# A graph network's last node update, done tile by tile inside the last edge pass instead of in a stage of its own

## The diff under test

The update stage is removed. While the pass is in turn k, tile k-3 is updated: ACT copies its sums and its transposed x out to small tiles, PE does its four products at the end of the turn's first half, and the moments, scalings and the residual are put as single instructions between the parts of DVE's steps, over this turn and the next ones. ACT's square root and DVE's reciprocal replace POOL's power, and DVE adds beta instead of POOL. Each tile is stored by itself; its node degrees come from a DRAM copy, 128 at a time. The last four tiles are done as one batch behind the last group. To free a PSUM bank for the node products, both groups' sums now share one bank, and PE sums a group in two halves: one between the first four and the last four edge products, one behind the turning of the next edge attributes. DVE makes the one-hot columns in the middle of adding the rows instead of ahead of it. A test of the group bases adds one more round of the pass to the count of rounds where a tile would be taken too early.

```diff
-                        sp.dma_start(degrow[0:1, :], sums[ONE:ONE + 1, 1, 0:NP]).then_inc(s_deg, 16)
+                        sp.dma_start(degs[:, :], sums[ONE:ONE + 1, 1, 0:NP]).then_inc(s_deg, 16)
...
-            QB, TB, AB, BETA = range(4), 4, (5, 6), 7
+        def sum_pass1(rows, ebuf, eaT, s, hid, hot, prod, var, std, rstd, one, end):
+            QB, TB, AB, NODE, CONST = range(4), 4, 5, 6, 7
...
+            LASTS = range(NI - 1 - LAGT, NT)
+            nodes = banks[NODE][:, 0:C]
...
+                    def store(t):
+                        sp.wait_ge(s_y, t + 1)
+                        sp.dma_start(out[bass.ds(t * P, P), :], y[:]).then_inc(s_out, 16)
+                    def load_degrees(t):
+                        need(sp, s_A, t)
+                        sp.dma_start(degt[:], degs[:, bass.ds(t * P, P)]).then_inc(s_deg, 16)
...
                 @block.gpsimd
                 def _(pool):
-                    @each(pool, NG // 2)
+                    @each(pool, NI)
                     def _(i):
                         for u in range(2):
                             pool.wait_ge(s_idx[u], 16 * i + 16)
                             need(pool, s_s, G // 2 * (2 * i + u - 1))
                             gather(tab3, rows, u, RW, idx, s_rows)
+                    for b in range(2):
+                        pool.wait_ge(e_ve, b + 1)
+                        nc.gpsimd.tensor_tensor(out=rs4[:], in0=ve4[:], in1=halfs[:, 0:5], op=ALU.pow).then_inc(e_rs, 1)
...
-                def products(pe, k, u):
+                def products(pe, k, u, half):
                     g = 2 * k + u
                     pe.wait_ge(s_eaTsb, g + 1)
-                    for j in range(G):
+                    for j in range(half * G // 2, (half + 1) * G // 2):
                         if j % 2 == 0:
...
-                def sum_group(pe, k, u):
+                def sum_group(pe, k, u, h):
                     g = 2 * k + u
-                    pe.wait_ge(s_act, 2 * g + 2)
-                    pe.wait_ge(s_hot, g + 1)
-                    need(pe, s_add[u], k)
+                    if h == 0:
+                        pe.wait_ge(s_act, 2 * g + 2)
+                        pe.wait_ge(s_hot, g + 1)
+                        need(pe, s_add[1 - u], k + u)
+                    for j in range(G):
+                        last = nc.tensor.matmul(banks[AB][:, h * WIN:(h + 1) * WIN],
+                                                hid[u][:, j, h * P:(h + 1) * P], hot[u][:, j, :],
+                                                start=j == 0, stop=j == G - 1)
+                    if h == HH - 1:
+                        last.then_inc(s_sum[u], 1)
+                def node_products(to, deg, x, sum_of):
+                    nc.tensor.matmul(to, deg, b2Wu[:], start=True, stop=False)
+                    nc.tensor.matmul(to, x, Wua[:], start=False, stop=False)
                     for h in range(HH):
-                        for j in range(G):
-                            last = nc.tensor.matmul(banks[AB[u]][:, h * WIN:(h + 1) * WIN],
-                                                    hid[u][:, j, h * P:(h + 1) * P], hot[u][:, j, :],
-                                                    start=j == 0, stop=j == G - 1)
-                    last.then_inc(s_sum[u], 1)
+                        last = nc.tensor.matmul(to, sum_of(h), W2Wu[:, h, :], start=False, stop=h == HH - 1)
+                    return last
+                def update_products(pe, t):
+                    pe.wait_ge(s_cp, t + 1)
+                    pe.wait_ge(s_deg, 16 * t + 16)
+                    need(pe, s_w1, t)
+                    node_products(nodes, degt[:], x1t[:], lambda h: sumT[:, h, :]).then_inc(s_A, 1)
+                def pe_turn(pe, k):
+                    first = isinstance(k, int)
+                    for u in range(2):
+                        products(pe, k, u, 0)
+                        if not (first and k < 1):
+                            sum_group(pe, k - 1, u, 0)
+                        products(pe, k, u, 1)
+                        if not (first and k == NI - 1 and u == 1):
+                            turn_edges(pe, k + u, 1 - u)
+                        if not (first and k < 1):
+                            sum_group(pe, k - 1, u, 1)
+                        if u == 0 and not (first and (k < LAGT or k == NI - 1)):
+                            update_products(pe, k - LAGT)
...
+                    for u in range(2):
+                        for h in range(HH):
+                            sum_group(pe, NI - 1, u, h)
+                    pe.wait_ge(s_add[1], NI)
+                    pe.wait_ge(s_w1, NI - LAGT - 1)
+                    pe.wait_ge(e_deg, 16)
+                    for k, t in enumerate(LASTS):
+                        at = slice(t * P, (t + 1) * P)
+                        last = node_products(banks[NODE][:, k * C:(k + 1) * C], deg3[:, k * P:(k + 1) * P], x1T[:, t, :],
+                                             lambda h: sums[:, h, at])
+                    last.then_inc(e_A, 1)
...
+                def copy_tile(act, t):
+                    act.wait_ge(s_add[1], t + 2)
+                    need(act, s_A, t)
+                    nc.scalar.copy(sumT[:], sums[:, :, bass.ds(t * P, P)])
+                    nc.scalar.copy(x1t[:], x1T[:, bass.ds(t, 1), :].rearrange("p t c -> p (t c)")).then_inc(s_cp, 1)
+                def node_deviation(act, t):
+                    act.wait_ge(s_ag, t + 1)
+                    n = 1 if isinstance(t, int) and t == 0 else 2
+                    nc.scalar.activation(sd[:, 0:n], ag[:, 0:n, 1], ACT.Sqrt, bias=epsb[:]).then_inc(s_sd, 1)
+                def normalized(act, t):
+                    act.wait_ge(s_sh, t + 1)
+                    need(act, s_out, 16 * t)
+                    nc.scalar.activation(y[:], u2[:], ACT.Identity, bias=sh[:], scale=rs[:, 1:2]).then_inc(s_y, 1)
+                def node_gelu(act, t):
+                    act.wait_ge(s_w, t + 1)
+                    nc.scalar.activation(w[:], w[:], ACT.Gelu).then_inc(s_gl, 1)
+                def act_turn(act, k):
+                    first = isinstance(k, int)
+                    t = k - LAGT
+                    begins = not first or 0 <= t < LASTS[0]
+                    has = lambda n: not first or t >= n
+                    for u in range(2):
+                        if u == 1 and has(2):
+                            normalized(act, t - 2)
+                        if not (first and k == NI - 1 and u == 1):
+                            keep_turned(act, k + u, 1 - u)
+                        if u == 0 and begins:
+                            copy_tile(act, t)
+                        if not (first and k + u < 1):
+                            gelu(act, k - 1 + u, 1 - u)
+                        if u == 0 and has(1):
+                            node_gelu(act, t - 1)
+                        deviation(act, k, u)
+                        if u == 1 and begins:
+                            node_deviation(act, t)
...
+                    piece(0)
...
+                def residual(v, t):
+                    v.wait_ge(s_gl, t + 1)
+                    need(v, s_y, t)
+                    nc.vector.scalar_tensor_tensor(out=u2[:], in0=x1s[:, bass.ds(t, 1), :].rearrange("p t c -> p (t c)"),
+                                                   scalar=2.0, in1=w[:], op0=ALU.mult, op1=ALU.add).then_inc(s_u2, 1)
+                def second_stats(v, t):
+                    v.wait_ge(s_u2, t + 1)
+                    nc.vector.bn_stats(st[:, 1, :], u2[:]).then_inc(s_b2, 1)
+                def second_moments(v, t):
+                    v.wait_ge(s_b2, t + 1)
+                    nc.vector.nop(nofuse=True)
+                    nc.vector.bn_aggr(ag[:, 1, :], st[:, 1, :])
+                def first_stats(v, t):
+                    v.wait_ge(s_A, t + 1)
+                    nc.vector.bn_stats(st[:, 0, :], nodes).then_inc(s_b1, 1)
+                def first_moments(v, t):
+                    v.wait_ge(s_b1, t + 1)
+                    nc.vector.nop(nofuse=True)
+                    nc.vector.bn_aggr(ag[:, 0, :], st[:, 0, :]).then_inc(s_ag, 1)
+                def roots(v, t):
+                    v.wait_ge(s_sd, t + 1)
+                    n = 1 if isinstance(t, int) and t == 0 else 2
+                    nc.vector.reciprocal(rs[:, 0:n], sd[:, 0:n]).then_inc(s_rs, 1)
+                def shift(v, t):
+                    v.wait_ge(s_rs, t + 2)
+                    nc.vector.scalar_tensor_tensor(out=sh[:], in0=ag[:, 1, 0:1], scalar=-1.0, in1=rs[:, 1:2], op0=ALU.mult,
+                                                   op1=ALU.mult).then_inc(s_sh, 1)
+                def by_gamma(v, t):
+                    v.wait_ge(s_rs, t + 1)
+                    nc.vector.scalar_tensor_tensor(out=w[:], in0=nodes, scalar=rs[:, 0:1], in1=gub[:],
+                                                   op0=ALU.mult, op1=ALU.mult).then_inc(s_w1, 1)
+                def plus_beta(v, t):
```

(186 more changed lines are left out.)

132 lines of the change are left out of this document (3 added, 129 removed).

## What the kernel has to compute

```python
# layer 0 gives x (SAGE convolutions, residual, layer norm); then layer 1, row = src, col = dst (sorted):
msg_in = concat([x[row], edge_attr], -1)                 # 100000 x (128 + 32)
h   = gelu(layernorm(msg_in @ W1 + b1, g1, be1))         # hidden 256
msg = h @ W2 + b2
agg = segment_sum(msg, col, num_segments=6250)
u   = gelu(layernorm(concat([x, agg], -1) @ Wu + bu, gu, beu))
out = layernorm(x + (u + x))                             # without gamma and beta
```

## The kernel as it stood

| | before |
|---|---|
| median of 3 runs | 2059.95 us (2055.02 to 2069.92) |
| profiled execution: its time, its span | 2061.85 us, 2060.1 us |
| DVE busy, share of the span | 1687.5 us, 82% |
| PE busy, share of the span | 1578.8 us, 77% |
| POOL busy, share of the span | 1423.1 us, 69% |
| ACT busy, share of the span | 1236.2 us, 60% |
| first and last adding of the even groups' sums (a turn apart each, 48 turns) | 951.9 us, 1936.1 us |
| last adding of sums begins / first fill product of the update stage | 1941.33 us / 1945.42 us |
| one tile's products in the update stage, first batch / last batches | 2.30 us / 1.28 us |
| one POOL power over 128x4 / over 128x8 | 1.02 us / 1.65 us |
| on DVE: one aggregate of moments / one residual over 128x128 | 0.158 us / 0.28 us |
| last store issued / end of the span | 2056.34 us / 2060.1 us |

### One profiled run, no edit

How to read it: one execution, slowest core, us unless ns; L and a number is a source line. 1 busy time by engine, 2 the same in 40 slices (tenths; PEclk the granted TensorE clock), 3 DMA queues, 4 the chain that set the end, 5 groups by cost and what they waited for, 6 DMA issues and landing times. The chain is left out here.

```text
span 2060.1 us, 49873 instructions
## 1 busy us (share of the span) xinstructions
PE 1578.8 (77%) x14090; PEld 1195.2 (58%) x14090; DVE 1687.5 (82%) x6236; ACT 1236.2 (60%) x1890; POOL 1423.1 (69%) x1413
## 2 busy tenths in 40 slices
PE   6888888869888886756777777777777777777796
PEld 5565556656565564534556656556566556566574
DVE  6898989939899996648888888888888888888546
ACT  2788989929899896334555545545555555555313
POOL 2577777727777776557777777777777777777235
PEclk7899999959999998667888888888888888888868
DMA  4100111110011110234444444444444444444101
GB/s 115 17 14 13 15 16 14 14 20 14 13 15 15 16 14 12 70 113 132 128 125 128 128 125 131 130 124 131 124 130 128 125 130 130 125 131 131 38 16 48
DMA packets 122036, 157.44 MB, mean 76 GB/s; under 512 B 59084, under 2 KB 95137, under 8 KB 121859
## 3 DMA queue, kind: packets, MB, share of 16 engines
q0 software_dynamic: 53504, 124.22, 23.6%
q1 hardware_dynamic: 67276, 30.72, 5.7%
q10 hardware_dynamic: 1078, 0.33, 0.1%
HBM read 143.09 MB, written 12.06 MB: 75 GB/s over the span
## 5 line engine op out<-in xcount | busy, mean ns | idle before, releaser
L676 POOL DMA_INDIRECT rows<-tab_x,idx x784 | 755.7, 964 | 267.2 <-issue 234.1
L894 ACT CAST counts<-banks 128x600 bf16<-128x600 f32 x1080 | 629.2, 705 | 77.4 <-PE banks L863 73.7
L863 PE MATMUL banks<-comp_hot,lo_hot 128*128 128x300 bf16 x2160 | 461.9, 299 | 78.2 <-DVE comp_hot L903 61.2
L1279 PE MATMUL banks<-WQ,eaT 32*128 32x289 f32 x1568 | 236.4, 507 | 280.1 <-DVE s L1369 278.7
L903 DVE TENSOR_SCALAR comp_hot<-wide,comp 128x600 bf16<-128x600 f16 x1080 | 398.0, 368 | 0.4 <-issue 0.4
L676 POOL DMA_INDIRECT rows<-tab_p,idx x248 | 279.1, 1125 | 126.7 <-issue 75.3
L1369 DVE TENSOR_TENSOR s<-rows,banks 128x578 f32<-128x578 f32 x392 | 279.9, 752 | 71.5 <-DMA rows<-tab_x,idx 41.5
L1383 DVE SCALAR_TENSOR_TENSOR hid<-s,rstd,bank 128x256 f32<-128x256 f32 x784 | 337.4, 472 | 0.0
L676 POOL DMA_INDIRECT rows<-tab_h,idx x248 | 279.7, 1128 | 80.8 <-issue 75.0
L1279 PEld LDWEIGHTS banks<-WQ,eaT 32*128 32x128 f32 x1568 | 101.2, 202 | 370.2 <-DVE s L1369 356.1
L1335 ACT ACTIVATE hid<-hid 128x1024 f32<-128x1024 f32 x196 | 207.2, 1057 | 174.2 <-DVE hid L1383 174.2
(11 more groups left out here) (252 smaller groups left out, 1576.3 us busy)
## 6 DMA issues: line engine op xcount, KB each, us to landing
ebuf<-in_edge_attr SPq DMA_DIRECT2D x98, 128.0 KB
rows<-tab_x,idx POOLq DMA_INDIRECT x784
tab_x<-n_tab SPq DMA_DIRECT2D x12, 578.0 KB, 3.8
rows<-tab_p,idx POOLq DMA_INDIRECT x248, 2.5
rows<-tab_h,idx POOLq DMA_INDIRECT x248, 2.7
out<-n_y SPq DMA_DIRECT2D x12, 256.0 KB, 2.3
idx<-in_src SPq DMA_DIRECT2D x160, 4.0 KB, 1.6
tab_p<-table SPq DMA_DIRECT2D x3, 256.0 KB, 3.2
```

What stands on the lines that cost most here:

```text
L676: nc.gpsimd.indirect_dma_start(out=rows[u][:, j, :], out_offset=None, in_=table[:, :], in_offset=bass.IndirectOffsetOnAxis(ap=idx[u][:, j: ...
L863: last = nc.tensor.matmul(Z[slot][:, b * 512:b * 512 + HB], lo_hot[oh][:], comp_hot[oh][:, b * HB:(b + 1) * HB], start=True, stop=True)
L894: nc.scalar.copy(to.rearrange("p (b a) w -> p b a w", b=2), of.rearrange("p b (a w) -> p b a w", w=W)).then_inc(f_act, 1)
L1279: nc.tensor.matmul(banks[QB[j % len(QB)]][:, 0:RW], eaT[u][q * EC:(q + 1) * EC, h, :], WQ[q * EC:(q + 1) * EC, :], start=True, stop=True). ...
```

## On the chip

Run time went up by 3.7%.

The changed kernel takes 2138.01 us (median of 4 runs, 2131.37 to 2140.14) against 2057.96 us before (the three runs above and a fourth): a ratio of 1.037, with a 95% interval of 1.033 to 1.041. The profiled execution took 2137.65 us, its span 2135.9 us.

A forecast was written before the change was run, and what follows sets the result against it. POOL's sixteen gathers were taken to keep a turn from falling below about 20.3 us, with DVE nearly level. The sum was 2060 - 85 (stage removed) + 30 (longer turns) = 2005 us, range 1978 to 2040 us.

The forecast's parts named there:

- DVE's waits for the products and gathered rows: In the last edge pass, DVE's waits ahead of the row additions were to stay at 1.1 us a turn.
- DVE's wait for the sums: In the last edge pass, DVE's wait of 1.45 us a turn for PE's sums should nearly go.
- the update's steps on DVE: Per tile in the pass, about 2.1 us of added DVE work; a turn grows by 0.6 to 0.7 us.
- the stage that was removed: Behind the pass, 118 us with its gap; some 33 us stay for the last four tiles, about 85 us given back.
- the strongest way to the other side: In the pass, waiting small steps and delayed second four products add 2 us or more a turn; about 2068 us.
- My 30 us for the pass: Cost of the longer turn, 21.1 us, 0.6 to 0.7 us more than before, over 45 turns: about 30 us.

## Looking back

### Why the prediction was wrong

I forecast 2005 us, a gain of 55 us; the kernel became 80 us slower. The sum had four steps: DVE's waits for the products and gathered rows, DVE's wait for the sums, the update's steps on DVE, and the stage that was removed.

**The main cause, a step that I took as settled.** I took DVE's waits ahead of its row additions to stay at 1.1 us a turn, and said of PE only that it has room. The waits rose to 164.7 us in 800 us of the pass, 4.9 us a turn. In the changed order PE does four edge products, then waits for the Gelu of the earlier group, then sums half of that group, and only then does the four products that DVE needs next. In the two groups of one turn it stands idle for 2.25 and 4.48 us; the granted clock is then 0.53 and 0.50 (0.50 is 1.2 GHz, 1.00 is 2.4 GHz), and the half sum takes 3.58 and 3.75 us where the other half takes 1.95 us at 1.00. DVE reaches the second pair of row additions 1.9 to 3.0 us before the products do. DVE then frees the gather buffers later, and POOL, which sets the pace of the pass, waits 140.1 us for it where it had waited 8.8. A turn goes from 20.4 to 23.8 us, and the pass up to its last adding grows by 165.3 us.

Three runs show that this is the cause. With the sums put back behind all eight products, and the whole update left in the pass, the kernel took 1963.6 us and 20.35 us a turn. With the changed order of PE alone put into the kernel before, it took 2163.8 us, 102 us more than before (one run). With the changed order kept and PE fed dummy products while it waited, it took 1965.0 us, with a granted clock of 0.99 over 200 us of the pass in place of 0.78. Order and clock act together: mending either is enough. With the sums put back, they still ran for 5.2 us at a clock of 0.70, and it cost nothing that can be seen, because the products that DVE needs next stand ahead of them.

The Trainium skill says in TensorE: Matmul & The Clock Gate, section "Loop structure matters more than you think", that the loop nest decides whether matmuls keep the full clock; its bad case is a long wait for a DMA between matmuls, behind which the clock is at half rate. The trace agrees on the drop, at 0.50 in the first half of the sums behind the idle stretch and 1.00 in the same place with dummy products, but the wait here is for ACT's Gelu, within PE's own order.

I had half of this as the strongest way to the other side: the update's small steps wait inside DVE's order, PE's sums delay the second four products, a turn grows by 2 us or more, the time is about 2068 us (2060 - 85 + 90 is 2065). All that is not faster by over 1% had a chance of 0.10 together. The delay of the products came, and a turn grew by 3.4 us; the small steps hardly waited (in 800 us, 1.7 us ahead of the residual and nothing that the profile shows ahead of the others). What I left out could be seen before the change. One turn of the kernel before has both costs of a group's sums, and its granted clock is 0.50 for the first 3 us of the slow one, from 1914.9 us, and 1.00 during the fast one:

```profile
1904.95 3.74 PE L1291 MATMUL bank<-hot,hid 128*128 128x128 f32 x32
...
1914.79 6.05 PE L1291 MATMUL banks<-hot,hid 128*128 128x128 f32 x32
```

Half of such a sum is 1.9 or 3.0 us, and more where the whole half runs at 0.50, as the 3.58 and 3.75 us show. In the changed kernel the Gelu that PE waits for ends at 1503.91 us, 0.8 us after DVE has begun the first pair of row additions, and DVE has work only up to 1506.55 us. With 1.9 us for the half sum the products are there at about that time, as the dummy products show (27.0 us of waiting in 800 us); with 3.6 us they are not.

**DVE's wait for the sums**, 1.45 us a turn, should nearly go: right. It is 0.0 us in the changed kernel and 0.4 us in 800 with the sums put back behind the products. With the split alone put into the kernel before it is 0.0 us too. So the split removes it, but isn't needed for that. A likely reason, which no run tried alone, is that DVE now makes the one-hot columns behind the first row additions: with the sums put back, PE begins to sum 3.2 and 3.6 us after the start of DVE's last adding, in the kernel before 4.4 and 5.2 us after it.

**The update's steps on DVE**, 2.1 us of work a turn less the wait that goes, and so 0.65 us of time: oversized. The nine steps last 2.05 us a turn, as forecast. But DVE's busy time grew by only 1.0 us a turn, from 17.7 to 18.7 us (519.6 of 600 us at 20.4 us a turn before, 551.4 of 600 us at 20.35 us with the sums put back). Small steps overlap the next one, as a timeline of the kernel with the sums put back shows, where the next start comes 0.20 us behind a step of 0.29 us:

```profile
1507.60 0.29 DVE L1567 BATCH_NORM_STATS2 n_st<-n_u 128x6 f32<-128x128 f32 x1
1507.80 0.40 DVE L1527 TENSOR_REDUCE var<-prod 128x8 f32<-128x256 f32 x1
```

The 1.0 us are less than the 1.45 us of wait that went, so the turn stayed at the pace of POOL's gathers, 16 of 0.96 us and 0.31 us of issue, 20.3 us. My 30 us for the pass were 0 where PE's order was not in the way, and that kernel, at 1963.6 us, would have fallen below my range of 1978 to 2040 us. With PE's order in the way the same steps come on top of DVE's waits: DVE is idle for about as long a turn with the order alone changed (5.2 us) as in the changed kernel (5.1 us), and the turn is 1.1 us shorter, 22.7 against 23.8 us.

**The stage that was removed**, 85 us: right. The time behind the last adding fell from 118.8 to 29.3 us, which is 89.5 us.

### What to carry to other kernels

Before work is put between two pieces that another engine needs soon, ask when its input arrives, not only whether it fits into the time: here four products that needed nothing from Gelu started only after the wait and the half sum ahead of them. Give PE's pieces behind a wait the duration that they have at the low clock (3.6 us here, not 1.95), and look at the granted clock of that very stretch, since the mean over the pass (0.78 here, 0.83 before) hides that one half runs at 0.50 and the other at 1.00. When a stage is folded into a pass that another engine paces, its work is free up to that pace; here 45 tiles of update cost nothing in time with the sums behind the products.

### What was not expected of the hardware

The same sixteen matmul records took 1.95 us or 3.58 to 3.75 us in one turn, the first half of a group the slow one both times, and 36 short dummy products a turn, work that computes nothing, made the kernel 173 us faster.

In the changed kernel the last store is issued at 2123.34 us, and DVE's first step after the pass (`rel`, which closes the round) begins 11.3 us later, at 2134.68 us; with the sums put back behind the products the same gap is 11.3 us (1949.37 to 1960.71 us). Before, `rel` came ahead of the update stage, and the last store was issued 3.8 us ahead of the end of the span. What fills these microseconds wasn't tried. Nor was a split of the sums by edge columns, whose first part would wait for the first of the two Gelus only.
